# A four-layer vision kernel: new instruction orders on TensorE, VectorE and ScalarE in its sampling stage

### What is the reference?

```python
h = relu(bn1(conv1x1(x, w1)))                     # 32 channels
off = conv3x3(h, woff) + boff                     # 27 channels: 9 y, 9 x, 9 mask
y, x_ = off[:, 2k] + base_y, off[:, 2k+1] + base_x
samp = bilinear(h, y, x_) * sigmoid(off[:, 18:])  # 4 corners of each of 9 taps
h = relu(bn2(einsum(samp, w2) + b2))
x = relu(bn3(conv1x1(h, w3)) + x)
```

### Which lines change?

Nothing is computed in another way, and but for one bank and the semaphores named here only the order of calls changes, on three engines:

- Product 0 (`l1_first_product`) passes the eight high parts of the table first and then the eight low parts; it waits for the low parts only between the two passes. On VectorE its hot tiles go ahead of the second low part.
- On TensorE `l1_table(1)` goes ahead of `l1_offsets_turn`. The mask's exponential waits for `frac`, and no longer `frac` for the exponential; mask and corner weights on VectorE come behind hot tiles 0 (`l1_mask` is a function of its own).
- `l1_corners_turn(0)` comes inside product 1, ahead of its chunks 6 and 7.
- Each later product is interrupted once, behind chunk 3, and conv, spread, askings and turns stand together there. Turns stand later. On VectorE the hot tiles of product i + 1 come ahead of `l1_weigh(i)` and the samples behind the hot tiles; `l1_weigh(7)` comes ahead of the first projection's low parts.
- `l2_shift_early` stands ahead of product 9's chunks 4 to 7; the turn of tile 7 behind two of the shifted scores.
- `l2_project(1)` and `l2_project(2)` stand right behind their tiles, the last with its values in bank d0 in place of a1. Their waits for the projection before are gone; `l2_project(2)` waits for the last weighing, and `l2_cross_queries(4)` for the last values.

```diff
@@ banks
         def v2_bank(g):
-            return (c1, a1, a1)[g]
+            return (c1, a1, d0)[g]
@@ TensorE
+            def l1_first_product():
+                pe.wait_ge(part_one, SIDES)
+                for part in range(PARTS16):
+                    if part:
+                        pe.wait_ge(part_two, SIDES)
+                    for k in range(TCHUNKS):
+                        if part == 0:
+                            pe.wait_ge(hot_ready, k + 1)
+                        last = nc.tensor.matmul(hot_bank(0), table16[:, k, part, :], hots(0)[:, k, :],
+                                                start=k == 0 and part == 0, stop=k == TCHUNKS - 1 and part == PARTS16 - 1)
+                last.then_inc(hot_mm, 1)
...
@@ l2_project
-                if g:
-                    pe.wait_ge(q2_ready, g)
-                    pe.wait_ge(k2_ready, g)
-                    pe.wait_ge(k2_copied, g)
-                    pe.wait_ge(v2_ready, g)
+                if g == 2:
+                    pe.wait_ge(weigh_done, PRODUCTS + 1)
@@ l2_cross_queries
-                if s > EARLY:
+                if s == EARLY:
+                    pe.wait_ge(v2_ready, 3)
+                else:
                     pe.wait_ge(queries_max, s - EARLY)
@@ order on TensorE
             l1_offsets()
+            l1_table(1)
             l1_offsets_turn()
-            l1_table(1)
             l1_asked(0)
             l1_asked(1)
             l1_x1(0)
-            l1_product(0)
+            l1_first_product()
             l1_asked(2)
             l1_x1(1)
-            l1_product(1)
+            l1_product(1, 0, 6)
+            l1_corners_turn(0)
+            l1_product(1, 6)
...
+            l1_product(4, 4)
+            l1_product(5, 0, 4)
+            l1_conv(4)
+            l1_spread(5)
+            l1_turn(2)
+            l1_turn(3)
             l1_asked(8)
             l1_asked(9)
-            l1_turn(2)
-            l1_product(5, 0, 4)
-            l1_conv(4)
-            l1_turn(3)
-            l1_product(5, 4, 6)
-            l1_spread(5)
-            l1_product(5, 6)
+            l1_product(5, 4)
...
             l1_product(7, 0, 4)
             l1_conv(6)
-            l1_product(7, 4, 6)
             l1_spread(7)
-            l1_product(7, 6)
+            l1_turn(4)
             l2_project(0)
-            l1_turn(5)
+            l1_product(7, 4)
             l1_product(8, 0, 4)
             l1_conv(7)
+            l1_spread(8)
+            l1_turn(5)
             l2_scores(0)
             l2_scores(1)
...
             l1_conv(8)
-            l1_product(9, 4, 6, 0)
             l1_spread(9)
             l1_turn(6)
-            l1_product(9, 6, TCHUNKS, 0)
             l2_shift_early()
+            l1_product(9, 4, TCHUNKS, 0)
             l1_product(9, 0, TCHUNKS, 1)
...
             l1_conv3(2)
+            l2_project(1)
             l2_values_early(1)
-            l2_project(1)
+            l2_project(2)
             l2_cross_keys(4)
@@ order on VectorE
             l1_part_two(0)
+            l1_hot(0)
             l1_part_two(1)
-            l1_hot(0)
+            l1_mask()
             l1_corners()
             l1_corner_parts()
             l1_hot(1)
             l1_x1(0)
+            l1_hot(2, 0, 4)
             l1_weigh(0)
-            l1_hot(2)
+            l1_hot(2, 4)
             l1_x1(1)
+            l3_weights()
             l1_weigh(1)
-            l3_weights()
+            l1_hot(3)
             l1_samples(0)
-            l1_hot(3)
             l1_weigh(2)
+            l1_hot(4)
             l1_samples(1)
-            l1_hot(4)
             l1_weigh(3)
...
             l1_hot(8)
+            l1_weigh(7)
             l2_project(0)
-            l1_weigh(7)
             l1_samples(5)
...
             l1_end(1)
+            l2_project(1)
             l1_end(2)
-            l2_project(1)
             l2_cross_keys(4)
+            l2_project(2)
             l2_cross_keys(5)
             l2_cross_queries(4)
-            l2_project(2)
```

More of the change, by code:

```diff
@@ L257, in build @@
         off4_mm, off4_copied, off_mm = sem("off4_mm"), sem("off4_copied"), sem("off_mm")
-        off_read, mask_exp, rows_ready = sem("off_read"), sem("mask_exp"), sem("rows_ready")
+        mask_exp, rows_ready = sem("mask_exp"), sem("rows_ready")
         got_in = sem("got_in")
@@ L708, in l1_corners_turn @@
                 last.then_inc(cw_mm, 1)
+            def l1_first_product():
[9 more added lines that the diff above has]
+                last.then_inc(hot_mm, 1)
             def l1_product(i, first=0, end=TCHUNKS, piece=None):
                 if first == 0:
[L713 to L716, removed]
+                    if piece == 1:
                         pe.wait_ge(weigh_done, i)
@@ L1039, in _ @@
             l1_x1(0)
-            l1_product(0)
+            l1_first_product()
             l1_asked(2)
             l1_x1(1)
-            l1_product(1)
+            l1_product(1, 0, 6)
+            l1_corners_turn(0)
+            l1_product(1, 6)
             l1_asked(3)
-            l1_corners_turn(0)
             l1_spread(0)
-            l1_asked(4)
-            l3_weights()
[L1049 to L1053, removed]
+            l3_weights()
+            l1_spread(1)
+            l1_product(2, 0, 4)
+            l1_conv(0)
+            l1_spread(2)
+            l1_asked(4)
+            l1_product(2, 4)
+            l1_product(3, 0, 4)
             l1_conv(1)
-            l1_product(2, 6)
+            l1_conv(2)
+            l1_spread(3)
             l1_asked(5)
@@ L1058, in _ @@
             l1_turn(0)
[L1059 to L1063, removed]
+            l1_product(3, 4)
+            l1_product(4, 0, 4)
+            l1_conv(3)
+            l1_spread(4)
             l1_asked(6)
@@ L1083, in _ @@
             l1_conv(5)
+            l1_spread(6)
             l1_conv3(0)
[L1085 to L1088, removed]
+            l1_product(6, 4)
             l1_product(7, 0, 4)
             l1_conv(6)
-            l1_product(7, 4, 6)
             l1_spread(7)
-            l1_product(7, 6)
+            l1_turn(4)
             l2_project(0)
-            l1_turn(5)
+            l1_product(7, 4)
             l1_product(8, 0, 4)
             l1_conv(7)
+            l1_spread(8)
+            l1_turn(5)
             l2_scores(0)
             l2_scores(1)
-            l1_product(8, 4, 6)
-            l1_spread(8)
-            l1_product(8, 6)
+            l1_product(8, 4)
             l2_scores(2)
@@ L1106, in _ @@
             l1_conv(8)
-            l1_product(9, 4, 6, 0)
             l1_spread(9)
             l1_turn(6)
-            l1_product(9, 6, TCHUNKS, 0)
             l2_shift_early()
+            l1_product(9, 4, TCHUNKS, 0)
             l1_product(9, 0, TCHUNKS, 1)
-            l1_turn(7)
             l2_shifted_early(0)
             l2_shifted_early(1)
+            l1_turn(7)
+            l2_shifted_early(2)
             l1_conv_dma(1)
             l1_conv(9, 0)
-            l2_shifted_early(2)
             l2_shifted_early(3)
@@ L1261, in l1_mask @@
             def l1_mask():
-                act.wait_ge(off_read, 1)
+                act.wait_ge(frac_ready, 1)
                 nc.scalar.activation(mexp[:, :, :], offs[:, :, YX:OFFS], ACT.Exp, scale=-1.0).then_inc(mask_exp, 1)
@@ L1452, in _ @@
             l1_spread(2)
+            l1_asked(4)
+            l1_spread(3)
             l1_asked(5)
             l1_corners_turn(1)
-            l1_spread(3)
+            l1_spread(4)
             l1_asked(6)
             l1_asked(7)
-            l1_spread(4)
+            l1_spread(5)
+            l1_turn(0)
             l1_asked(8)
             l1_asked(9)
-            l1_turn(0)
-            l1_spread(5)
             l1_conv2(0)
@@ L1593, in l1_rows @@
                 dve.wait_ge(off_mm, 1)
-                nc.vector.tensor_scalar(low[:, :, :], offs[:, :, 0:YX], LAST_ANCHOR, ROUND, ALU.min, ALU.add).then_inc(off_read, 1)
+                nc.vector.tensor_scalar(low[:, :, :], offs[:, :, 0:YX], LAST_ANCHOR, ROUND, ALU.min, ALU.add)
                 dve.drain()
@@ L1599, in l1_rows, with l1_mask @@
                                                float(CELLS), low[:, :, TAPS:TAPS + DMA_TAPS], ALU.mult, ALU.add).then_inc(rows_ready, 1)
-                dve.wait_ge(mask_exp, 1)
                 nc.vector.scalar_tensor_tensor(frac[:, :, :], offs[:, :, 0:YX], 0.5, low[:, :, :], ALU.add, ALU.subtract)\
                     .then_inc(frac_ready, 1)
+            def l1_mask():
+                dve.wait_ge(mask_exp, 1)
                 nc.vector.tensor_scalar(mask[:, :, :], mexp[:, :, :], 1.0, None, ALU.add)
@@ L1610, in l1_part_two, with l1_hot @@
                     .then_inc(part_two, 1)
-            def l1_hot(i):
+            def l1_hot(i, first=0, end=TCHUNKS):
                 dve.wait_ge(asked_ready, i + 1)
@@ L1615, in l1_hot @@
                     dve.wait_ge(hot_mm, i - SLOTS + 1)
-                for k in range(TCHUNKS):
+                for k in range(first, end):
```

(13 more changed lines are left out.)

### Where does the old version spend its time?

The page is one execution under the profiler, slowest core; times in us unless marked ns, Lnnn a source line. Parts: engine busy times, 40 slices in busy tenths (PEclk is TensorE's granted clock), DMA queues, the critical chain, the costliest instruction groups (busy, mean ns, idle before and its releaser), DMA issues.

```text
span 191.7 us, 2555 instructions; the slowest of 8 cores (185.4 to 191.7 us)
## 1 busy us (share of the span) xinstructions
PE 167.8 (88%) x915; PEld 101.9 (53%) x915; DVE 108.7 (57%) x272; ACT 80.3 (42%) x158; POOL 43.2 (23%) x54
## 2 busy tenths in 40 slices
PE   6999999997498799999685797896997999799994
PEld 1575653564453323443133234566964998378993
DVE  0757873352695759999464627423583017856531
ACT  2833557363512222344206011474405666666550
POOL 2034000200545755665570000006000003000000
PEclk9999999999999789999999579998599999999999
DMA  4330000001012111110110000000000000000001
GB/s 119 103 138 0 0 3 0 2 0 58 24 33 55 41 29 44 41 43 27 55 41 14 0 3 0 0 0 0 3 0 0 0 3 2 0 0 0 3 0 55
DMA packets 2332, 4.51 MB, mean 24 GB/s; under 512 B 656, under 2 KB 1296, under 8 KB 2320
## 3 DMA queue, kind: packets, MB, share of 16 engines
q0 software_dynamic: 1024, 2.10, 3.9%
q1 hardware_dynamic: 1008, 1.73, 2.9%
q10 hardware_dynamic: 288, 0.52, 0.8%
HBM read 3.82 MB, written 0.52 MB: 23 GB/s over the span
## 4 chain that ended last, share of the span: by engine, by line
PE 72%; DVE 10%; ACT 7%; issue 5%; DVEq 2%; DMA 2%; ACTq 0%
PE pd L725 18%; PE pd L966 4%; PE pq L588 3%; PE pa L747 3%; PE pc L602 2%; DMA x<-x_dram 2%; PE pd L602 2%; PE pq L823 2%; PE pq L953 2%; PE pa L534 2%; PE pq L873 2%; PE pa L873 2%; PE pq L541 2%; ACT cells L1244 2%; PE pc L737 2%
## 5 line engine op out<-in xcount | busy, mean ns | idle before, releaser
L502 POOL DMA_INDIRECT got<-cell_table,rows_all x32 | 31.6, 988 | 30.4 <-DMA got<-cell_table,rows_all 12.4
L725 PE MATMUL pd<-hot_late,table 128*128 128x512 f16 (+1 forms) x112 | 25.7, 368 | 0.0
L1184 ACT ACTIVATE corner_rows<-pc 128x512 f32<-128x512 f32 x10 | 6.0, 597 | 34.6 <-PE pc L737 31.0
L725 PE MATMUL pd<-expT,table 128*128 128x512 f16 x64 | 16.7, 409 | 3.9 <-DVE expT L1617 3.9
L725 PEld LDWEIGHTS pd<-hot_late,table 128*128 128x128 f16 x112 | 10.4, 102 | 11.7 <-issue 4.3
L1617 DVE TENSOR_SCALAR hot_late<-asked,wts 128x512 f16<-128x512 f16 x48 | 14.4, 371 | 0.6 <-issue 0.3
L725 PEld LDWEIGHTS pd<-expT,table 128*128 128x128 f16 x64 | 6.1, 103 | 12.3 <-issue 5.2
L1651 DVE TENSOR_TENSOR hot_weighed<-pd,corner_rows 128x512 f32<-128x512 f32 (+1 forms) x11 | 7.0, 639 | 9.8 <-ACT corner_rows L1184 5.7
L1225 ACT ACTIVATE expT<-pq 128x512 f32<-128x512 f32 x16 | 8.8, 599 | 5.3 <-PE pq L588 5.1
L1617 DVE TENSOR_SCALAR expT<-asked,wts 128x512 f16<-128x512 f16 x32 | 9.7, 376 | 0.1
L509 POOL TENSOR_SCALAR base<-x,gbv 128x512 f32<-128x512 f32 x2 | 3.1, 1564 | 28.7 <-ACT x L1304 28.7
(11 more groups left out here) (328 smaller groups left out, 356.3 us busy)
## 6 DMA issues: line engine op xcount, KB each, us to landing
wts<-weights_dram SPq DMA_DIRECT2D x1, 1006.0 KB, 5.6
x<-x_dram ACTq DMA_DIRECT2D x2, 256.0 KB, 4.7
got<-cell_table,rows_all POOLq DMA_INDIRECT x32
cell_table<-tabS SPq DMA_DIRECT2D x1, 256.0 KB, 2.4
out_dram<-got SPq DMA_DIRECT2D x1, 128.0 KB, 1.8
out_dram<-got SPq DMA_DIRECT2D x2, 64.0 KB, 1.5
wts<-weights_dram SPq DMA_DIRECT2D x1, 96.5 KB, 5.0
wts<-weights_dram SPq DMA_DIRECT2D x1, 71.5 KB, 3.9
```

Of the source, the lines that this page charges most:

```text
L502: nc.gpsimd.indirect_dma_start(got[:, t, k, :], None, table, bass.IndirectOffsetOnAxis(ap=rows_all[:, at:at + 1], axis=0)).then_inc(got_in ...
L725: last = nc.tensor.matmul(to, table16[:, k, part, :], hots(i)[:, k, own], start=k == 0 and part == 0, stop=k == TCHUNKS - 1 and part == PA ...
L1184: return nc.scalar.activation(to, bank, ACT.Copy)
```

### How long did it take before?

| what | us |
|---|---|
| median of 3 runs (lowest, highest) | 193.87 (192.97, 216.8) |
| the profiled execution | 193.55 |
| span of its slowest core (core 2) | 191.7 |
| the other cores' spans | 185.4 to 191.6 |
| TensorE busy in core 2 | 167.8 (88%) |
| VectorE busy | 108.7 (57%) |
| ScalarE busy | 80.3 (42%) |
| GpSimd busy | 43.2 (23%) |

### What did the forecast say?

TensorE was taken to bound the sampling stage at some 5.1 us a product, plus waits and clock falls. From 193.55 us, 11.1 of gains (4.7 order, 6.4 clock) less one remaining fall of 2.1 gave 184.6 us; range 181.5 to 189.5.

### What happened to the run time?

Faster: a run takes 5.1% less time than it did.

The changed kernel took 183.89 us (median of 4 runs, 182.97 to 185.14) beside 194.41 for the kernel before on the same chip: a ratio of 0.9487, 95% interval 0.9394 to 0.9579. The forecast was 184.6 us.

A forecast was written before the change was run, and what follows sets the result against it.

The forecast's parts named there:

- The front, 1.9 us: First table to product 2: product 0 starts during the hot tiles, first weighing and product 2 come earlier; gain 1.9 us.
- The clock near 64, 1.7 us: Product 2's first half ran at 1.2 GHz near 64 us; 1.7 us gained if shorter TensorE gaps keep the clock up.
- Breaks, 0.10 each: From product 2 on, each return to an interrupted product costs TensorE 0.10 us; seven removed, 0.7 us gained.
- New waits of 1.7, 1.2, 0.35 and 1.7 us: TensorE waits for VectorE at turn 3, turn 5, scores 2 and 3 (for maxima) and turn 6; 4.95 us lost in all.
- The projections, 0.1 us of order: Last output projection to the shift: the new order of the last projections gains 0.1 us, bounds −1 and 1.
- Order 4.7, clock 6.4: Whole gain of 11.1 us split: 4.7 from the order of calls, 6.4 from clock falls that go away.
- the sum said 11.1: All gains on core 2 added, 1.9 + 1.7 + 2.7 + 2.3 + 2.4 + 0.1 = 11.1 us, before any remaining clock fall.
- One fall remains, 2.1 us: One drop to 1.2 GHz, of mean size 6.4 / 3 = 2.1 us, was left in the forecast time.
- the 2.4 between the cores is the third clock fall: Last output projection to the shift: core 2's excess over core 0, 2.4 us, is low clock and counted as gained.
- all falls return: Rival: waits are replaced and all three clock falls stay on the slowest core; 188.9 us, chance 0.19.
- the waits are only exchanged: Rival: VectorE's order sets the sampling stage's end, turn waits sum to 7 us again, falls stay; 191.7 us, chance 0.08.
- slower: Rival: turn 3's wait recurs each product, which then runs at 1.2 GHz; 203 us at four products, chance 0.04.

The follow-up runs named there:

- front_back: The changed kernel with the front (product 0, second table, mask, fractions, corner turn) ordered as before the change; 186.73 us, ratio 0.959 to the kernel before.
- cuts_back: The changed kernel with products 2 to 6 cut in three pieces again, the spread alone behind chunks 4 and 5; 183.50 us, ratio 0.941 to the kernel before.
- before_warm: The kernel before with 40 filler matmuls in TensorE's waits, its order unchanged; 187.13 us, ratio 0.960 to the kernel before.

### Why was the prediction right, and where it was off?

- **The front, 1.9 us:** measured 1.86 to the first weighing and 2.2 to product 2. The step was right: the corner weights begin 9.3 us behind the first table (54.10 on core 0) where they began at 10.65 (54.59 on core 2); that the corner turn inside product 1 gives the rest is argued, as front_back undoes both together. It brings back 1.9 of product 2's 2.2 us. The other 0.3 is likely hot tiles 2, half of which now stand ahead of the first weighing: before, product 2 waited 1.18 us for them.
- **The clock near 64, 1.7 us:** gone on all eight cores, and back on seven of eight with the front undone. That waits over 1 us are what brings it down, as the step suggests, isn't borne out: in front_back it fell behind waits of 0.82 us and less.
- **Breaks, 0.10 each:** 0.11. The Trainium skill (TensorE: Matmul & The Clock Gate, "Step-by-step: what each phase is for") says that the next tile's weights load while this tile's matmul runs. In this kernel that did not make a break free; cuts_back shows the price and not what it is made of.
- **New waits of 1.7, 1.2, 0.35 and 1.7 us:** 1.62, 1.33, 0.66 and 1.50, in the places named. The sum, 4.95, measured 5.1. The wait for maxima was mis-sized: it is nearly twice what was forecast.
- **The projections, 0.1 us of order:** 0.0.
- **Order 4.7, clock 6.4:** 5.0 and 6.8 by before_warm. The way shrank by 11.8 us from core 2 before to core 1 after, where the sum said 11.1; both parts were a little small.
- **One fall remains, 2.1 us:** right in number, as no core has more than one on the way, and off in place and size. I put it behind one of the three new waits. There it came on cores 2 and 6 (at 39 us, behind turn 3, some 1.7 us: half of product 5 took 3.10). On the slowest core and two others it came in the cross scores instead, a step in which I had counted the fall as gone, and cost 0.7 us of the way and 0.7 behind it, 1.4 together. Here the step that failed is "the 2.4 between the cores is the third clock fall", with all 2.4 counted as won: behind it stands a later, cheaper one of 1.4.
- **The span:** 101.7 to 90.6 is 11.1 us between the slowest cores; 0.8 us of a later start (44.77 against 43.94) and 0.7 behind the shift are given back, and 9.5 remain. That the slowest core's L0 may run 0.8 us later had no term. The forecast had the way shrink by 9.0 (11.1 less a fall of 2.1); it shrank by 11.1, and the late start and the time behind the shift took back 1.5. So that 184.6 met 183.89 this closely is partly luck.
- The rivals "all falls return", "the waits are only exchanged" and "slower" didn't come. The slower one named turn 3's place rightly; VectorE does catch up, as turn 4 without a wait shows.

### What carries over to other kernels?

Replay the order by hand from the durations of the trace, engine by engine, before moving a call: here it placed four new waits within 0.3 us, and taking out those of turns 3 and 6 again brought another 3% (ratios to the kernel before of 0.949 and 0.919). Then replay once more: the wait of turn 5 only moved to the scores behind it. Price each TensorE wait twice, once for itself and once for the half-speed stretch that may follow; more than half of what the slowest core gained on the way was the second. And since the slowest of eight cores is the time, read the part that was changed on each core from a common event, or the start of another stage is taken for the change.

### What did the runs show of the hardware?

Fillers inside TensorE's waits, with nothing else changed, took 4% off an already tuned kernel. On one and the same program the clock falls at different waits on different cores: before, the wait of 3.62 us ahead of turn 5 was followed by a fall on core 2, while core 0 fell at the 2.25 us wait ahead of turn 4 and kept full clock through the 3.62. Once turn 3's wait was closed, five cores fell behind the next ones, of 1.33 and 1.50 us. And no long wait just ahead is needed: in front_back the clock of core 5 fell behind waits of 0.82, 0.15 and 0.41 us, with a longer one of 2.48 only 12 us earlier, while core 1 kept full clock through 1.00, 0.15 and 0.41.
